# A recommendation network's interaction layer: one order of work per engine, the rounding remainder of the weights in halves, and paired gram rounds

### What does this kernel compute?

```
sparse_embed = emb_tables[field_idx[None, :], x_sparse]        # 512 x 26 x 64, gathered
z = sparse_embed.reshape(B, 26 * 64)
gram = einsum('bik,bjk->bij', sparse_embed, sparse_embed)      # 26 x 26 per sample
inner = gram[:, iu, ju]                                        # 325 pairs above the diagonal
dnn_in = concatenate([x_dense, z, inner])                      # 512 x 2002
h = relu(dnn_in @ w1 + b1)                                     # w1: 2002 x 2002
out = sigmoid(h @ w2 + b2)                                     # 512 x 1
```

### Which lines change?

The single list is gone. A list of the products and gram rounds is kept, and from it a model of the engines (durations of every kind of operation, landing times of gathers and loads) makes one order for each engine: at every moment an engine takes, of the operations whose inputs the model says are there, the one that is wanted first. TensorE may pick among the next six entries of its list. Either ScalarE or VectorE may take each ET copy and each evacuation copy, whichever is free in the model. Further:

- w_lo is made in two halves of 500 columns, and a product waits for one half at a time.
- The gathers of the last two groups come all for batch tile 0, then all for batch tile 1, and so do their products.
- Of the eight gram rounds each of batch tiles 0 and 1, four each are taken in pairs, as all rounds of 2 and 3 were before: one tile in one row half of the array and one accumulator bank, the other tile in the others.
- 25 instead of 15 matmuls on a constant at the start; two instead of three weight loads ahead of the wait for the first gathers; the row indices are computed in two pieces, the first four columns ahead.
- The two transposing copies of the last group are shared between ScalarE and VectorE; the copy to G has its two free dimensions in the other order.
- Turns of batch tiles 2 and 3 wait for the ET copies of their own part instead of all.

```diff
-ARRIVALS = [(bt, g) for a in (0, 2) for g in GROUP_ORDER for bt in (a, a + 1)]
+ARRIVALS = ([(bt, g) for g in GROUP_ORDER[:-2] for bt in (0, 1)] + [(bt, g) for bt in (0, 1) for g in GROUP_ORDER[-2:]]
+            + [(bt, g) for g in GROUP_ORDER for bt in (2, 3)])
...
-WARM = 15
+WARM = 25
+EARLY = 2
+AHEAD = 6
+PATIENCE = 0.5
+SOON = 4
...
-GRAM_ROUNDS = [((bt,), rnd) for bt in (0, 1) for rnd in range(ROUNDS)] + [((2, 3), rnd) for rnd in range(ROUNDS)]
+ALONE = ROUNDS // 2
+GRAM_ROUNDS = ([((0, rnd, rnd % 2),) for rnd in range(ALONE)]
+               + [((0, ALONE + rnd, 0), (1, rnd, 1)) for rnd in range(ROUNDS - ALONE)]
+               + [((1, rnd, rnd % 2),) for rnd in range(ROUNDS - ALONE, ROUNDS)]
+               + [((2, rnd, 0), (3, rnd, 1)) for rnd in range(ROUNDS)])
...
+        if engine == "pe":
+            near = []
+            for s in left[:AHEAD]:
...
+            can = [(at, n, s) for n, s in enumerate(near) if (at := pe_ready(s)) is not None]
+            soon = [(n, at, s) for at, n, s in can if at <= clock["pe"] + (PATIENCE if n == 0 else 0.01)]
...
+        can = [op for op, at in ready[engine].items() if at <= clock[engine] + 0.01]
...
+        run(engine, min(can, key=lambda op: (wanted(op), str(op))))
...
-STEPS, USED = make_steps()
+ORDERS, USED, _ = make_orders()
+ACT_OPS, DVE_OPS, PE_OPS, SP_OPS = [ORDERS[e] for e in ("act", "dve", "pe", "sp")]
...
-            return v.rearrange("i (g s j) -> i g s j", g=PER_BANK, s=4)[:, :, s, :]
+            return v.rearrange("i (g s j) -> i j s g", g=PER_BANK, s=4)[:, :, s, :]
...
-            v = G[Q * r:Q * r + FIELDS, :, Q * s + PER_BANK * rnd:Q * s + PER_BANK * (rnd + 1)]
-            return v.rearrange("i j g -> i g j")
+            return G[Q * r:Q * r + FIELDS, :, Q * s + PER_BANK * rnd:Q * s + PER_BANK * (rnd + 1)]
...
-                    nc.vector.tensor_tensor(lo, w_source(m), hi.bitcast(F32), ALU.subtract).then_inc(w_split, 1)
+                    cols = CHUNK_COLS[PIECES[USED[m]][2]][q]
+                    nc.vector.tensor_tensor(lo[:, cols], w_source(m)[:, cols], hi[:, cols].bitcast(F32), ALU.subtract)\
+                      .then_inc(w_split, 1)
...
                     for q, cols in enumerate(CHUNK_COLS[h]):
+                        pe.wait_ge(w_split, 2 * RANK[n] + q + 1)
                         for m, (x, w) in enumerate(((xh, hi), (xh, lo), (xl, hi))):
```

More of the change, by code:

```diff
@@ L145, in make_todo, with piece_of, key_of, cell_at @@
     return todo
[L148 to L160, removed]
+def piece_of(step):
+    return PIECES[step[1]]
+def key_of(step):
+    t = piece_of(step)[1]
+    return (step[2], GROUP_OF[t] if t < ZT else None)
+def cell_at(step):
+    ph, t, h = piece_of(step)
+    return cell_of(step[2], t, h)
+def et_wide(part):
+    return ET_PARTS[part][1] - ET_PARTS[part][0] > 1
@@ new lines, in part_of, with length @@
+def part_of(g):
+    return next(p for p, (a, b) in enumerate(ET_PARTS) if a <= g < b)
+PE_LEN = {"product": 1.38, "gram": 0.98}
+ACT_LEN = {"hi": 1.05, "x24": 0.55, "x_hi": 0.43, "et": 0.43, "evac": 0.40, "park": 0.62}
+DVE_LEN = {"lo": 0.70, "turn": 0.46, "x24": 0.60, "x_lo": 0.44, "et": 0.34, "evac": 0.40, "park": 0.70, "drain": 0.86}
+HOP = 0.08
+NEVER = 1.0e9
+def length(engine, op):
+    if op[0] == "et" and et_wide(op[2]):
+        return 0.65 if engine == "act" else 0.46
+    if op[0] in ("x_hi", "x_lo") and op[2] is None:
+        return 0.78
+    if op[0] == "drain" and op[1][2] == "inner":
+        return 1.6
+    return (ACT_LEN if engine == "act" else DVE_LEN)[op[0]]
@@ L163, in make_steps, with make_orders @@
+def make_orders():
     todo = make_todo()
-    order = []
+    pieces = []
     for s in todo:
[L166 to L169, removed]
+        if s[0] == "product" and s[1] not in pieces:
+            pieces.append(s[1])
+    rank = {n: m for m, n in enumerate(pieces)}
+    uses = {n: [s for s in todo if s[:2] == ("product", n)] for n in pieces}
+    cells, keys = {}, {}
     for s in todo:
@@ L171, in make_steps @@
         if s[0] == "product":
[L172 to L282, removed]
-            else:
-                return
@@ L341, in make_steps @@
[L341 to L360 removed]
+            cells.setdefault(cell_at(s), []).append(s)
@@ new lines, in make_orders @@
+            keys.setdefault(key_of(s), []).append(s)
+    rounds = [n for n in range(len(GRAM_ROUNDS))]
+    bts_of = {n: [bt for bt, rnd, _ in GRAM_ROUNDS[n]] for n in rounds}
+    starts_of = {n: [bt for bt, rnd, _ in GRAM_ROUNDS[n] if rnd == 0] for n in rounds}
+    follower = {}
+    for n in rounds:
+        if GRAM_BACK[n] is not None:
+            for m in range(n):
+                if {x[2] for x in GRAM_ROUNDS[m]} & {x[2] for x in GRAM_ROUNDS[n]}:
+                    follower.setdefault(m, n)
@@ new lines, in make_orders @@
+    order_of_cells = {}
+    for s in todo:
+        if s[0] == "product":
+            c = cell_at(s)
+            order_of_cells.setdefault(SLOT[c], [])
+            if c not in order_of_cells[SLOT[c]]:
+                order_of_cells[SLOT[c]].append(c)
+    clock = {"act": 1.0, "dve": 4.4, "pe": 0.0}
+    pool_at, queue_at = 3.6, 0.0
+    done, ready = {}, {"act": {}, "dve": {}}
+    orders = {"act": [], "dve": [], "pe": [], "sp": []}
+    sp_events = []
+    w_landed, x_landed, left = [], [], list(todo)
@@ new lines, in make_orders, with offer, load, gather @@
+    next_hi = 0
+    e_landed = []
+    pe_done = {}
+    def offer(engine, op, at):
+        ready[engine][op] = at
+    def load(m, at):
+        nonlocal queue_at
+        queue_at = max(at + 1.4, queue_at) + 2.1
+        w_landed.append(queue_at)
+        sp_events.append((at, ("load", m)))
+    def gather():
+        nonlocal pool_at
+        while len(e_landed) < len(ARRIVALS):
+            k = len(e_landed)
+            if k >= ER:
+                if ("turn", k - ER) not in done:
+                    return
+                pool_at = max(pool_at, done["turn", k - ER] + HOP)
+            pool_at += (1.3 if k < 2 else 1.49) * GROUP_GATHERS[ARRIVALS[k][1]]
+            e_landed.append(pool_at + 2.3)
@@ new lines, in all_done, with et_ops, evac_ops, gram_rounds @@
+    def all_done(things):
+        if any(x not in done for x in things):
+            return None
+        return max([done[x] for x in things], default=0.0)
+    def et_ops(bt, parts=range(len(ET_PARTS))):
+        return [("et", bt, p, i, h) for p in parts for i in range(2 if ET_PARTS[p][0] == LAST else 4) for h in (0, 1)]
+    def evac_ops(n, bt=None):
+        return [("evac", n, u, s) for u, x in enumerate(GRAM_ROUNDS[n]) if bt in (None, x[0]) for s in range(4)]
+    def gram_rounds(bt):
+        return [n for n in rounds if bt in bts_of[n]]
@@ new lines, in make_orders, with offer_once, update @@
+    offered = set()
+    def offer_once(engine, op, at):
+        if (engine, op) not in offered:
+            offered.add((engine, op))
+            offer(engine, op, at)
+    def update():
+        nonlocal next_hi
+        gather()
+        while len(w_landed) < len(pieces):
+            m = len(w_landed)
+            if m < EARLY:
+                load(m, 1.2)
+            elif m < EARLY + 2:
+                load(m, e_landed[m - EARLY])
+            elif m < RAW:
+                load(m, w_landed[-1] - 2.0)
+            elif ("lo", m - RAW, 1) in done:
+                load(m, done["lo", m - RAW, 1] + HOP)
+            else:
+                break
+        while next_hi < len(w_landed):
+            free = 0.0
+            if next_hi >= HL:
+                free = all_done([("p",) + s for s in uses[pieces[next_hi - HL]]])
+                if free is None:
+                    break
+            offer_once("act", ("hi", next_hi), max(w_landed[next_hi], free + HOP))
+            next_hi += 1
+        for k, (bt, g) in enumerate(ARRIVALS[:len(e_landed)]):
+            if ("turn", k) in done or (k and ("turn", k - 1) not in done):
+                continue
+            free = all_done(et_ops(bt - 2, [part_of(g)])) if bt >= 2 else 0.0
+            if free is not None:
+                offer_once("dve", ("turn", k), max(e_landed[k], free + HOP))
+        for bt in range(BT):
+            for part, (a, b) in enumerate(ET_PARTS):
+                at = all_done([("x_lo", bt, g) for g in range(a, b)])
+                free = all_done([("gram", n) for n in gram_rounds(bt - 2)]) if bt >= 2 else 0.0
+                if at is not None and free is not None:
+                    for op in et_ops(bt, [part]):
+                        for engine in ("act", "dve"):
+                            offer_once(engine, op, max(at, free + HOP))
+            if bt < 2 or ("stored", bt - 2) in done:
+                stored = done.get(("stored", bt - 2), 0.0)
+                for n in gram_rounds(bt):
+                    if ("gram", n) in done:
+                        for op in evac_ops(n, bt):
+                            for engine in ("act", "dve"):
```

(188 more changed lines are left out.)

422 lines of the change are left out of this document (185 added, 237 removed).

### What did one profiled run look like?

How to read it: one execution, slowest core, us unless ns; L and a number is a source line. 1 busy time by engine, 2 the same in 40 slices (tenths; PEclk the granted TensorE clock), 3 DMA queues, 4 the chain that set the end, 5 groups by cost and what they waited for, 6 DMA issues and landing times.

```text
span 250.0 us, 3278 instructions
## 1 busy us (share of the span) xinstructions
PE 220.7 (88%) x1054; PEld 178.2 (71%) x1054; DVE 158.9 (64%) x291; ACT 150.4 (60%) x273; POOL 137.1 (55%) x214
## 2 busy tenths in 40 slices
PE   8269897889999949999999999699999989899894
PEld 8148675668788738887768887587888766688683
DVE  1258544765847694677699974686877775704652
ACT  2359247767657775877579816799795575703200
POOL 5888888888878888788888888770000000000000
PEclk9858999999999985999599999999999999999999
DMA  6748973856553763134357681483878722023000
GB/s 222 232 120 282 333 257 77 248 185 233 168 201 97 228 172 105 22 75 132 79 139 262 181 240 52 110 287 126 272 257 298 215 82 69 3 65 89 10 1 0
DMA packets 14694, 38.92 MB, mean 156 GB/s; under 512 B 3417, under 2 KB 4769, under 8 KB 14573
## 3 DMA queue, kind: packets, MB, share of 16 engines
q1 hardware_dynamic: 11140, 35.22, 44.9%
q0 software_dynamic: 3328, 3.41, 5.8%
q10 hardware_dynamic: 209, 0.08, 0.1%
HBM read 37.31 MB, written 1.39 MB: 155 GB/s over the span
## 4 chain that ended last, share of the span: by engine, by line
POOL 46%; PE 18%; issue 13%; DMA 9%; DVE 8%; ACT 4%; SPq 2%; POOLq 0%; ACTq 0%; DVEq 0%
POOL E L570 37%; PE slot L786 15%; POOL pace L575 8%; DMA E<-emb,row_idx 4%; DVE G L695 3%; PE slot L760 3%; DMA gram_dram<-G 3%; ACT w_hi L590 2%; DVE w_lo L657 2%; SPq L552 2%; ACT ET L609 2%; DMA x_in<-gram_dram 1%; DMA x_idx<-idx 1%; DVE T L671 1%; DVE ET L682 1%
## 5 line engine op out<-in xcount | busy, mean ns | idle before, releaser
L570 POOL DMA_INDIRECT E<-emb,row_idx x104 | 111.7, 1074 | 30.2 <-POOL pace L575 27.6
L786 PE MATMUL slot<-w_hi,x_hi 128*128 128x500 f32 (+5 forms) x256 | 105.2, 411 | 17.3 <-DVE w_lo L657 12.0
L786 PE MATMUL slot<-w_lo,x_hi 128*128 128x500 f32 (+5 forms) x256 | 102.1, 399 | 0.0
L786 PE MATMUL slot<-w_hi,x_lo 128*128 128x500 f32 (+5 forms) x256 | 101.6, 397 | 0.0
L657 DVE TENSOR_TENSOR w_lo<-w_raw,w_hi 128x1000 fp32r<-128x1000 f32 (+5 forms) x64 | 74.8, 1199 | 27.3 <-ACT w_hi L590 27.0
L786 PEld LDWEIGHTS slot<-w_hi,x_hi 128*128 128x128 f32 (+2 forms) x256 | 49.7, 194 | 34.1 <-DVE w_lo L657 14.5
L590 ACT CAST w_hi<-w_raw 128x1000 fp32r<-128x1000 f32 (+5 forms) x64 | 63.5, 1027 | 3.0 <-PE slot L786 1.4
L786 PEld LDWEIGHTS slot<-w_hi,x_lo 128*128 128x128 f32 (+2 forms) x256 | 49.7, 194 | 10.4
L786 PEld LDWEIGHTS slot<-w_lo,x_hi 128*128 128x128 f32 (+2 forms) x256 | 49.9, 195 | 9.1
L609 ACT COPY ET<-T 32x256 f32<-32x256 f32 (+1 forms) x80 | 42.8, 535 | 1.6
L760 PEld LDWEIGHTS slot<-ET 64*128 64x128 f32 x256 | 25.2, 200 | 13.4 <-issue 9.0
(11 more groups left out here) (26 smaller groups left out, 37.7 us busy)
## 6 DMA issues: line engine op xcount, KB each, us to landing
w_raw<-w SPq DMA_DIRECT2D x26, 501.0 KB
w_raw<-w SPq DMA_DIRECT2D x26, 500.0 KB
w_raw<-w SPq DMA_DIRECT2D x4, 457.9 KB
w_raw<-w SPq DMA_DIRECT2D x4, 457.0 KB
E<-emb,row_idx POOLq DMA_INDIRECT x104, 3.8
gram_dram<-G SPq DMA_DIRECT2D x4, 338.0 KB
w_all<-w SPq DMA_DIRECT2D x1, 1001.0 KB, 7.4
w_raw<-w SPq DMA_DIRECT2D x2, 411.0 KB
```

Source lines behind the costliest of these rows:

```text
L570: nc.gpsimd.indirect_dma_start(out=E[:, k % ER, j, :], out_offset=None, in_=emb_rows, in_offset=bass.IndirectOffsetOnAxis(ap=row_idx[:, at ...
L786: last = nc.tensor.matmul(slot[s][:, q * BANK:q * BANK + CHUNKS[h][q][1]], x, w[:, cols], start=(first and m == 0), stop=(end and m == 2))
```

### How fast was the old version?

| | us |
|---|---|
| median of 3 runs | 252.06 |
| lowest and highest | 250.37, 254.59 |
| profiled execution, its own time | 251.95 |
| profiled execution, its span | 250.0 |
| TensorE busy in the span | 220.7 |
| VectorE busy | 158.9 |
| ScalarE busy | 150.4 |
| GpSimd busy | 137.1 |

### What was expected?

The prediction took TensorE, busy 220.7 of 250.0 us, to bound the kernel. Gains of 15.6 us, less 2 us for w_lo instructions and 3 us for mistimed orders, net about 11 us: 241 us, range 232 to 249.

### Did it help?

The edit saved 5.2% of the run time.

The changed kernel took 239.0 us, median of 10 executions (237.36 to 241.41). The kernel before, run beside it, took 253.58 us, median of 10 (250.37 to 260.07). The ratio is 0.948, with a 95% interval of 0.943 to 0.953. Some executions run at a lower mean granted clock and take longer (the kernel before, in later comparisons, 255.9 to 266 us at 0.88 to 0.93, against 250.7 to 254.5 at 0.93 to 0.95), and the ratios leave them out, so a ratio can differ a little from that of the medians.

A forecast was written before the change was run, and what follows sets the result against it.

The forecast's parts named there:

- Warm start and halves of w_lo: At the start: ten more matmuls and w_lo in halves together gain about 4 us; phase A's gathers (about 80 us) limit it.
- The 3.5 us wait for the ET copies: TensorE's wait for ET: tile 0's gram rounds fill TensorE while tile 1's last gathers land, gaining 3 us.
- Pairs, 3.6 us: Gram rounds: pairing half of 128 matmuls, sixteen taking 1.14 us paired against 2.03 alone, gains 3.6 us.
- Two us of clock from 115 to 130 us: TensorE at 115 to 130 us: fewer idle gaps give back perhaps 2 of 3.4 us lost to the clock.
- Three us after 130 us: After 130 us: separate orders save half of 3.1 us waiting for G and 3.4 for w_lo, 3 us.
- The cost of 64 more instructions for w_lo: On VectorE: about 0.17 us fixed cost each, 11 us in all, 2 us of it on the path.
- Three us for orders that miss the real times: Engine orders: a cost of 3 us was set against the gains for orders that miss the real times.
- the strongest way to the other side: Fixed modelled orders: a late landing blocks ready work, VectorE's added 11 us delay w_lo; about 256 us. Slower by over 2%: 0.07.
- The tail: From the last evacuation at 219 us through store, read and last products: it stays, with no gain.

### Why was the prediction right, and where its sum was off?

**The main cause is the order in which the engines take their work, above all ScalarE and VectorE.** The changed kernel is 5.2% faster (0.948 of before, 0.943 to 0.953). With the same change, but ScalarE and VectorE taking operations in the order in which they become ready instead of by how soon they are wanted, it took 1.001 of before (0.993 to 1.008) and TensorE was idle 32.4 us instead of 20.6: with a bad order the other parts give nothing. That run is an extreme, not the order of the kernel before: its orders cost more than the old ones did, since they ate the other parts' gain too. The other way round, the kernel before in its own order with 25 instead of 15 opening matmuls, w_lo (the rounding remainder of the weights) in halves and the cheaper copies to G (of the gram results) reached 0.985 (0.979 to 0.990). With the new orders and batch tile 0 ahead, but no pairs, it was 0.961 (0.951 to 0.971); with neither pairs nor tile 0 ahead 0.958 (0.933 to 0.984). The pairs brought the last 1.3 points. So it is roughly 1.5 points for the three parts, 2.4 for the orders (an estimate from the two ratios, by their intervals give or take 1.1) and 1.3 for the pairs. The 2.4 hold more than the choice of what comes next: that either engine may take a copy, TensorE's own list, two early loads, the indices in two pieces, the first gathers without a pause between them and the shared transposing copies came along with the orders and were not tried apart.

**What a better order is, in one place.** The timeline of ScalarE and VectorE in the kernel before, with the TensorE wait that follows (times in us from the span's start: start, duration, what, and in brackets the idle time before it and what ended it):

```profile
153.39 2.63 ACT L609 COPY ET<-T 32x256 f32<-32x256 f32 x4
```

```profile
156.04 1.02 ACT L590 CAST w_hi<-w_raw 128x1000 fp32r<-128x1000 f32 x1
157.10 1.20 DVE L657 TENSOR_TENSOR w_lo<-w_raw,w_hi 128x1000 fp32r<-128x1000 f32 x1 [2.40 <-ACT w_hi L590]
...
158.36 0.49 PE L786 MATMUL slot<-w_hi,x_hi 128*128 128x500 f32 x1 [2.60 <-DVE w_lo L657]
```

Four ET copies (the embeddings copied for the gram rounds), not used before the round at 194.5 us, went ahead of a weight split that TensorE wanted at 155.8 us. Their 2.63 us are about the 2.60 us that TensorE then waits. In the changed kernel TensorE is busy 60.00 of 60 us from 130 to 190, before 57.24.

**What the prediction said, point by point.** It forecast 241 us (232 to 249), 11 us under 252, and faster by over 2% at 0.76; the time was 239.0 us beside 253.58, and by the spans 12.6 us were won.

- *Warm start and halves of w_lo, 4 us, bounded by the gathers.* The direction was right, the size too large. By 20 us 24 matmuls of products have started against 13, but by 80 us 251 against 246, so 5 ahead, about 1.1 us at 0.23 us each. TensorE waits 9.1 us instead of 4.1 for x_lo (the remainder of the gathered inputs): it arrives earlier and stands for the gathers, as the prediction feared, but more strongly. Nor are these two parts what made the start earlier: the first product starts at 10.50 us instead of 12.09, but with them and the cheaper copies alone it started at 11.88. In the changed kernel ScalarE splits the first weight piece at 5.25 us, while the gathers are under way, and not at 9.79 us behind their copies (10.00 with the three parts alone); that is a gain of the orders.
- *The 3.5 us wait for the ET copies goes by batch tile 0 ahead, 3 us.* The wait is gone, and with the new orders it is gone even when the gathers of tiles 0 and 1 come side by side. So the new orders are enough to remove it, and tile 0 ahead, to which the prediction gave it, isn't needed for that. Without pairs, tile 0 ahead showed no gain (0.961 with it, 0.958 without, the latter with a wide interval).
- *Pairs, 3.6 us, from 2.03 us for sixteen gram matmul records alone and 1.14 paired.* Right: without them 0.961 against 0.948, 1.3 points or 3.4 us. The Trainium skill, TensorEngine Tiling (Array Packing), section Theoretical Speedup, gives up to 2 times for a small dimension of at most 64; the trace has 2.03 to 1.14, 1.78 times.
- *Two us of clock from 115 to 130 us, from fewer idle gaps.* This step failed. The clock there stayed at 0.78 (0.77 before), and from 95 to 115 us it fell from 0.91 to 0.74, behind new waits: 1.60 and 2.39 us for copies to G at 102 to 107 us, and then 2.45 us for the gram results read back, to 116.93 us. Thirty-two records of lone gram matmuls between the last two of these waits took 7.12 us at 0.50; at the 2.03 us for sixteen that the kernel before shows, they would take 4.06.
- *Three us after 130 us, half of the waits for G and for w_lo there.* This was the most mis-sized term: it was about 7.5. The first paired gram round of tiles 2 and 3 starts at 186.04 us instead of 194.45, 8.4 us earlier; at 130 us the changed kernel was 22 matmuls of products ahead (360 against 338), about 5.0 us at 0.23 us each. So 3.4 us came between (idle time there fell from 2.8 us to none), and 4.1 us more from there to the store of the last gram result. Of the latter the prediction had allowed half of 3.1 us. It did not price the exchange of two dimensions in the copy to G, which takes the copy from 363 and 368 ns to 237 and 261 and the period of a round and a product from 2.78 us to 2.63; with the old copies put back the kernel took 241.1 us, about 1.5 us more by the ratios (0.954 against 0.948).
- *The cost of 64 more instructions for w_lo, 11 us of VectorE, 2 on the path.* Half of the 11: a half takes 0.67 us against 1.20 for the whole, and w_lo's busy time rose from 74.8 to 80.5 us. VectorE's total fell all the same, from 158.9 to 155.7 us, mostly because its copies to G took 17.0 us instead of 23.5. No wait of TensorE for w_lo is left, so the trace shows nothing of the 2 us on the path.
- *Three us for orders that miss the real times.* They do, and the new hole of 4.0 us at 102 to 107 us, among the gram rounds of tiles 0 and 1, shows it. VectorE in the changed kernel:

```profile
105.04 0.45 DVE L851 STREAM_TRANSPOSE T<-E 128x256 f32<-128x256 f32 x1 [1.11 <-DMA E<-emb,row_idx]
105.41 0.64 DVE L834 TENSOR_TENSOR w_lo<-w_raw,w_hi 117x500 fp32r<-117x500 f32 x1
106.08 1.14 DVE L887 COPY G<-slot 26x104 f32<-26x104 f32 x4
```

VectorE stood 1.11 us for a gather that landed later than it got to the turn, and did a weight half, before it emptied the bank that TensorE needed; ScalarE stood for the same turn with its four copies behind it. TensorE waited 2.39 us. The order has placed the turn earlier than the gather's real landing. The other wait, 1.60 us, has ScalarE's four copies at its end, which came behind a weight split that had stood 0.49 us for its load. This is the strongest way to the other side that the prediction named, and it costs a few us, not the 15 that 256 us would have meant. How much an order made from truer landing times would win back was not tried.

The errors offset each other. Taken by stretches, the prediction had gains of 4 us up to 80 us, where 1.1 came; of 8.6 us from 80 to 130 us (3 for ET, 3.6 for the pairs, 2 for the clock), where 3.9 came; and of 3 us after it, where 7.5 came. That is 12.5 us against its 15.6 before costs and 10.6 after them. So TensorE's idle time was rightly named as what can be won, and most waits that were to go did go, but that 241 us lies so near to 239.0 is partly luck.

The tail behaved as predicted (nothing to be won there): 30.6 us from the last store of gram results to the end in both kernels.

### What carries over to other kernels?

When work is static and an engine serves several consumers, order its operations by when the result is wanted, not by when the input is there: in this kernel that choice stood between 0.948 and 1.001 of the old time. Then look in the trace for an engine that stands for a transfer with wanted work behind it, and move that wait later. And read what a copy writes: here, exchanging two dimensions of the copy so that it writes in short runs took about a third off it, and no cost of it showed.

### What did the runs show of the hardware?

- A copy of 26 partitions by 104 floats from the accumulators, read in runs of 26 and written with a hop of 512 bytes at each element, took 363 ns on ScalarE and 368 on VectorE (334 and 337 where the changed kernel was given the old copies). Read with hops and written in runs of four floats (16 bytes) it took 237 ns on ScalarE and 264 on VectorE. Reading and writing changed together, so neither is shown by itself. The Trainium skill, SBUF — State Buffer, section Door 1: The DMA port swizzle, says that SBUF has 16-byte lines, so that four fp32 in a row go at full rate and each crossing pays; by that rule, the trace agrees. Its other half, 8-byte lines in PSUM with slower matmuls, no run here tests; the hopping reads of these copies did not cancel the gain.
- The clock in the gram stage is not a fixed property of TensorE's instruction stream. In the traced execution of the kernel before it was back at 1.00 from 100 us on, after a wait of 3.54 us that ended at 92.7 us. With only the copies to G cheaper, the same list of matmuls, after a wait of 3.46 us, stayed at 0.50 (1.2 GHz) from 95 to 115 us, although TensorE was busy in all of it:

```profile
95.00:115.00 20.00, 20.00 (x70) 16.47 (x69) 5.60 (x20) 7.41 (x27) 16.19 (x29) 0.50 0.12 33
```

  Sixteen records of lone gram matmuls then take 3.74 us instead of 2.03. Why the clock stayed low there is not shown. In the changed kernel the clock falls to 0.50 between 105 and 120 us, behind the waits of 1.60 and 2.39 us, and comes back after 120 us.
